# Hidden-layer products of a mixture of experts issued in pairs behind every second output product

## The diff under test

Behind the output product of an even chunk k, TensorE now issues two hidden products, those of chunks k+3 and k+4, the second after a wait for the gelu of chunk k+1, which frees its bank. Behind an odd chunk it issues none. ScalarE does the gelus of k+3 and k+4 together at the even chunks. All else stands at the place between the chunks where it stood.

```diff
+                def ahead_hidden(k):
+
+                    if k < CHUNKS:
+                        hidden(k, j)
+                    elif doing_a:
+                        if k == CHUNKS:
+                            pe.wait_ge(ul_ready, 2 * a + 2)
+                        hidden(k - CHUNKS, sa)
+
                 def chunks(first, end):
...
                         if c == HCH - 1:
                             last.then_inc(yp_ready, 1)
-                        if k + 3 < CHUNKS:
-                            hidden(k + 3, j)
-                        elif doing_a:
-                            if k + 3 == CHUNKS:
-                                pe.wait_ge(ul_ready, 2 * a + 2)
-                            hidden(k + 3 - CHUNKS, sa)
+                        if k % 2 == 0:
+                            ahead_hidden(k + 3)
+                            pe.wait_ge(gelu_done, n * CHUNKS + k + 2)
+                            ahead_hidden(k + 4)
...
                 def chunks(first, end):
                     for k in range(first, end if doing_m else first):
-                        if k + 3 < CHUNKS:
-                            gelu(k + 3, n)
-                        elif doing_a:
-                            gelu(k + 3 - CHUNKS, a)
+                        for ahead in (k + 3, k + 4) if k % 2 == 0 else ():
+                            if ahead < CHUNKS:
+                                gelu(ahead, n)
+                            elif doing_a:
+                                gelu(ahead - CHUNKS, a)
                         if k % HCH == HCH - 1:
                             weigh(k // HCH)
```

## What the kernel has to compute

```
x = x + conv3x3_binary(layernorm(x))            # block 0
t = layernorm(x)
h = gelu(einsum('bsd,edh->ebsh', t, w1) + b1)   # 96 -> 384, four experts
y = einsum('ebsh,ehd->ebsd', h, w2) + b2        # 384 -> 96
x = x + einsum('bse,ebsd->bsd', masked, y)
x = x + window_ratio(layernorm(x))              # block 1
t = layernorm(x)
x = x + bitlinear2(gelu(bitlinear1(t)))         # sign weights, 8-bit groupwise scales
```

## The kernel as it stood

| | |
|---|---|
| three runs, us | 801.46 to 804.27, median 803.2 |
| the profiled execution, us | 801.75 |
| its span, us | 800.0 |
| TensorE (PE) busy | 766.1 us, 96% |
| VectorE (DVE) busy | 682.6 us, 85% |
| ScalarE (ACT) busy | 546.2 us, 68% |
| GpSimd (POOL) busy | 183.8 us, 23% |
| the chain that ended last | PE 56%, DVE 24%, ACT 11%, issue 5% |
| hidden products, PE lines 519, 520, 521 | 384 each; mean 427, 343 and 342 ns |
| output products, PE line 605 | 2688 instructions; mean 261 ns |

### One profiled run, no edit

The page is one execution under the profiler, slowest core; times in us unless marked ns, Lnnn a source line. Parts: engine busy times, 40 slices in busy tenths (PEclk is TensorE's granted clock), DMA queues, the critical chain, the costliest instruction groups (busy, mean ns, idle before and its releaser), DMA issues.

```text
span 800.0 us, 17787 instructions
## 1 busy us (share of the span) xinstructions
PE 766.1 (96%) x6341; PEld 724.8 (91%) x6341; DVE 682.6 (85%) x1801; ACT 546.2 (68%) x1432; POOL 183.8 (23%) x171
## 2 busy tenths in 40 slices
PE   9899999999999999999999999989999999999893
PEld 4699989999999999999899999979999999999793
DVE  6677888989899898898989889878998989874877
ACT  4467576776869596785959678585776949567661
POOL 3222131312131221312123122211412132140123
PEclk9799999999999999999999999999999999999987
DMA  7000000000000000000000010000100000000004
GB/s 151 1 1 1 2 16 2 16 2 16 2 17 1 17 1 2 16 1 17 16 16 17 1 31 2 17 18 2 31 2 16 17 16 17 1 16 2 10 7 107
DMA packets 29594, 12.93 MB, mean 16 GB/s; under 512 B 28892, under 2 KB 29373, under 8 KB 29502
## 3 DMA queue, kind: packets, MB, share of 16 engines
q1 hardware_dynamic: 29502, 11.74, 6.3%
HBM read 6.92 MB, written 4.82 MB: 15 GB/s over the span
## 4 chain that ended last, share of the span: by engine, by line
PE 56%; DVE 24%; ACT 11%; issue 5%; POOL 1%; DMA 1%; DVEq 0%; ACTq 0%; POOLq 0%
PE yp L605 18%; PE aux L571 6%; PE hp L519 5%; PE hp L520 5%; PE hp L521 5%; DVE conv L1181 4%; PE aux L532 4%; PE aux L526 4%; DVE ln_st L1142 3%; DVE den L1307 3%; ACT u L955 3%; ACT xn L955 3%; ACT h L886 2%; ACT part L897 2%; PE aux L510 2%
## 5 line engine op out<-in xcount | busy, mean ns | idle before, releaser
L605 PE MATMUL yp<-w2s,h 128*112 128x96 f32 x2688 | 324.1, 261 | 3.6 <-ACT h L886 2.3
L886 ACT ACTIVATE h<-hp 128x448 f32<-128x448 f32 (+1 forms) x384 | 193.2, 503 | 179.7 <-PE hp L521 176.2
L605 PEld LDWEIGHTS yp<-w2s,h 128*112 128x112 f32 x2688 | 304.9, 178 | 8.9 <-issue 2.7
L1595 POOL TENSOR_TENSOR ln_rstd<-ln_var,minus_half 112x7 f32<-112x7 f32 x63 | 112.2, 1782 | 423.0 <-DVE ln_var L1156 423.0
L519 PE MATMUL hp<-uh,w1h 97*128 97x448 f32 (+1 forms) x384 | 164.1, 427 | 0.0
L520 PE MATMUL hp<-ul,w1h 97*128 97x448 f32 (+1 forms) x384 | 131.8, 343 | 0.0
L521 PE MATMUL hp<-uh,w1l 97*128 97x448 f32 (+1 forms) x384 | 131.3, 342 | 0.0
L1181 DVE SCALAR_TENSOR_TENSOR conv<-xpad,taps,conv 96x784 f32<-96x784 f32 x124 | 127.6, 1029 | 3.3
L897 ACT ACTIVATE part<-yp,gates 112x96 f32<-112x96 f32 x448 | 117.0, 350 | 0.4 <-PE yp L605 0.4
L1262 DVE TENSOR_TENSOR tok<-tok,part 112x384 f32<-112x384 f32 (+1 forms) x128 | 67.5, 527 | 38.6 <-ACT part L897 34.1
L521 PEld LDWEIGHTS hp<-uh,w1l 97*128 97x128 f32 x384 | 72.6, 189 | 3.2
(11 more groups left out here) (194 smaller groups left out, 1209.1 us busy)
## 6 DMA issues: line engine op xcount, KB each, us to landing
tok<-in_x_dram SPq DMA_DIRECT2D x16, 294.0 KB, 3.1
out_dram<-y SPq DMA_DIRECT2D x12, 294.0 KB, 2.9
out_dram<-u SPq DMA_DIRECT2D x2, 294.0 KB, 3.3
w_raw<-in_L_ffn_w_dram SPq DMA_DIRECT2D x1, 576.0 KB
w2s<-in_L_ffn_w_dram SPq DMA_DIRECT2D x1, 576.0 KB, 6.4
kst<-in_const_dram SPq DMA_DIRECT2D x1, 531.0 KB, 4.5
b_raw<-in_L_ffn_b_dram SPq DMA_DIRECT2D x21, 1.5 KB
out_dram<-x SPq DMA_DIRECT2D x1, 294.0 KB, 2.9
```

The source lines that it names most:

```text
L605: last = mm(yp[seg % 2][0:TP, i * CH:(i + 1) * CH], hbuf[k % 4][:, i * TP:(i + 1) * TP], w2s[:, e, c, :], start=(c == 0 and i == 0), stop= ...
L886: nc.scalar.activation(hbuf[k % 4][:, 0:wd], hp[k % 3][:, 0:wd], ACT.Gelu).then_inc(gelu_done, 1)
L1595: gp.tensor_tensor(rstd[k][:, :], var[k][:, :], minus_half[:, :], ALU.pow).then_inc(rstd_ready[k], 1)
```

## Measured

Slower: a run takes 0.79% more time than it did.

The changed kernel takes 808.95 us (median of four executions, 807.45 to 810.74) against 802.33 us for the kernel before: a ratio of 1.0079, with a 95% interval from 1.0053 to 1.0105. It is slower by 6.6 us.

The account below looks back on a forecast made before the run. It took TensorE (96% busy) as a bound, but the last chain also ran through VectorE's taps and ScalarE. Of 17 us saved on TensorE, 6 to 16 would reach the end; taking 8 gave 795.0 us, range 786.5 to 802.5.

Parts of the forecast that it names:

- A switch from an output to a hidden product costs 0.09 us: TensorE, first matmul of a hidden product behind an output product: 0.29 against 0.20 us; 192 x 0.09 = 17 us saved.
- TensorE's own stretch, from the taps to the second block's products: Stretch TensorE alone bounds: four second-in-pair hidden products save 0.36 us an image, 6 us over 16 images.
- TensorE would wait for VectorE's taps in the rest of the period: Outside the stretch TensorE alone bounds: TensorE would come to VectorE's taps sooner and wait, so not all 17 us arrives.
- The order of the side work changes by at most one hidden product, and the gelus that release the output products keep as much time as before: Work between the chunks: shifts by at most one hidden product; gelus releasing output products keep their time; no loss counted.
- The strongest way to the other side: ScalarE at even chunks waits 0.7 us for a second hidden product: 11 less 6 us, about 808 us; slower chance 0.13.
- The time falls by 6 to 16 us: Whole kernel: savings of 6 to 16 us, 8 taken, giving 795.0 us; faster by over 0.3% chance 0.72.

## Looking back

### Why the prediction was wrong

The prediction was 795.0 us, faster; measured were 808.95 us against 802.33.

The main cause: ScalarE works through its list in order, and the second gelu of a pair now stands ahead of the weighing of an expert sum at chunk 14. The weighing came 0.45 us later: some 0.1 us until the second hidden product was done, the rest the gelu itself. VectorE had already been waiting 0.50 us for that weighing in the kernel before, on a path through its reciprocal and ratio that was only 0.27 us shorter than TensorE's, which set an image's period there. So the period went over to VectorE and ScalarE: a full image took 47.00 us instead of 46.53, and eleven of them lost 4.8 us. With only ScalarE's gelus put back to one a chunk, and all of TensorE's pairs kept, the kernel took 799.84 us against 801.27 before. With only that one weighing put back between the two gelus the full image took 46.61 us, and 3.7 of the 4.8 us came back. With that one pair and its gelus alone in the kernel before, a full image took 46.85 us, and the time was 806.03 us against 801.45. So of the 0.47 us of a full image, 0.32 to 0.39 hang on this one weighing; no run takes the rest apart.

Point by point:

- *A switch from an output to a hidden product costs 0.09 us.* Mis-sized: 0.03 us. Only the start of the hidden product was looked at. The last matmul of the output product ahead of it takes 0.06 us less when a hidden product follows, so taking a switch away is worth 0.03 us: 192 x 0.03 = 6 us of TensorE's time over 16 images, an estimate, and not 17. Lengths could not have told this. The Trainium skill, "Perfetto Trace Analysis", section "Tensor Engine Instruction (MATMUL, LD_WEIGHTS)", says that the end of a TensorE instruction in the profile is an estimate, a model and no measurement; the trace agrees, for in the changed kernel six instructions of an output product are shown 0.75 us long both ahead of an fp32 product and ahead of a hidden one, while the next matmul starts 0.59 and 0.53 us after they do.
- *TensorE's own stretch, from the taps to the second block's products, would keep its share, at least 6 us.* Mis-sized by the same price, and in the changed kernel overtaken by the weighing. Four switches of 0.03 us are 0.12 us an image. With the gelus as before, which leaves TensorE's pairs at work, that stretch took 15.60 us instead of 15.71, a full image gained 0.10 us and the whole kernel 1.4. That TensorE would wait for VectorE's taps in the rest of the period held there: it stood idle for 0.57 us ahead of the transposes.
- *The order of the side work changes by at most one hidden product, and the gelus that release the output products keep as much time as before.* This is the step that decided. It failed: on ScalarE the weighing was put behind a whole gelu, which is no release of an output product and stood in no term of the sum. It asked which gelus TensorE waits for, and not what stands behind a gelu on ScalarE. The page before already had the row that would have asked, shown below this point: VectorE idle for 34.1 us until a weighing. Its size alone tells no loss, as it fell to 24.8 us in the changed kernel, where VectorE's own work came later too. Nothing on ScalarE looks urgent at 68% busy, and it was idle for 4.42 us just before the pair; what counts is only what it does first when its input comes.

The row of the page before for VectorE's waits:

```profile
L1262 DVE TENSOR_TENSOR tok<-tok,part 112x384 f32<-112x384 f32 (+1 forms) x128 | 67.5, 527 | 38.6 <-ACT part L897 34.1
```

- *The strongest way to the other side: ScalarE waits about 0.7 us for a second hidden product before it copies and weighs, about 808 us.* This is in the main what happened, with 0.13 as the chance of a slower kernel, and at another price: the weighing came 0.45 us late and not 0.7, as ScalarE waited only some 0.1 us for the second product and then did its gelu. That its 808 us lies near the measured 808.95 is in part luck, since it takes off 6 us of savings, of which the runs showed 1.4 at most.
- *The time falls by 6 to 16 us, with a range from 786.5 to 802.5.* These do not go together: from 803.2 us such a fall gives 787 to 797, and the upper end of the range is a fall of 0.7 us.
- *In the early images* something else binds. There a cast that VectorE waits for came behind the second gelu, so the convolution ended some 0.6 us later, and TensorE waited for it; then the transposes of its second half stood behind two hidden products. With those transposes alone put between the two products an early image took 42.95 us, with the gelus alone put back 42.81, with both as changed 43.41 and before 42.86. So either of the two undone takes that loss away, some 0.55 us in each of the three early images (in one of them the fall of the clock lies over it). But one hidden product moved ahead of these transposes in the kernel before, with no gelu moved, also cost it: 43.32 us. There TensorE began the first half's transposes 29.06 us after GpSimd's addition, as in the kernel before (29.07 us). With all pairs and the old gelus it began them at 28.55 us, and that half microsecond makes up for the second hidden product ahead of the second half's.

The rows for the cast, in an early image of the changed kernel, ScalarE and then VectorE:

```profile
209.12 1.01 ACT L893 ACTIVATE h<-hp 128x448 f32<-128x448 f32 x2
209.98 0.47 ACT L927 CAST u2h<-aux 96x336 fp32r<-96x336 f32 x1
...
210.49 0.51 DVE L1251 TENSOR_TENSOR u2l<-aux,u2h 96x336 fp32r<-96x336 f32 x1 [0.56 <-ACT u2h L927]
```

Both delays rest on ScalarE keeping its order even when a later instruction has its input. The Trainium skill, "PSUM — Partial Sum Buffer", section "Engine vs sequencer instructions", says that ScalarE's queue is strictly first in, first out. The trace agrees: the last output product that the weighing reads ended at 462.77 us (462.02 and 0.75), and ScalarE stood idle from there to 463.30, when the first gelu had its input; the weighing began only at 464.10, behind both gelus.

What stays open: by the images' periods the early and the full ones together lost 3 x 0.55 + 4.8 = 6.5 us, beside the measured 6.6; but single executions of one kernel lie up to 4 us apart, with different granted clocks, so the split is an estimate, good to about 1 us. In the two profiled executions another 0.45 us lie ahead of the first addition (101.09 us against 100.64).

### What to carry to other kernels

When instructions are grouped on one engine, look at what stands behind the group on every engine that copies the grouping, and at who waits for that; the price is the length of what was moved ahead and the wait for its input, and it is paid where the next engine was already waiting, less the lead that its path still had (with the one pair alone, 0.46 us of delay cost a full image 0.32 us). Here all the pairs on TensorE together cost nothing (799.84 us against 801.27), and the copied order on ScalarE cost, though one pair alone ahead of urgent transposes cost 0.46 us in an early image. A cost between two matmuls is read from the starts of both neighbours, over a run that includes the matmul ahead and the one behind, since the one may give back what the other takes.

### What the runs showed of the hardware

That the last fp32 matmul ahead of a hidden product takes 0.06 us less than one ahead of another fp32 product (six instructions in 0.53 us instead of 0.59) was not expected: the next matmul starts that much earlier, though the profile shows the six equally long.

The clock granted to TensorE moved the time of one and the same kernel. Four executions of the changed kernel had mean granted clocks from 0.979 to 0.987 of full speed and times from 810.74 to 807.45 us. In the profiled one a stretch at the lower level, 1.2 GHz, fell into an image (106.7 to 113.5 us, clock 0.50); that image took 45.16 us (GpSimd's additions at 101.09 and 146.25) where it took 42.60 before. Ahead of it TensorE had been busy from 60 to 100 us without a gap (40.00 us, clock 1.00), and then 2.15 us of the 3 from 100 to 103. In the kernel before it had been as busy up to 100 us, then 2.70 us of these 3, and the clock stayed at 1.00 up to 143 us. What set the fall off is not shown.
